# A fourth staging buffer, with the first stage, the router and the last tiles in another order

## The chip, the cores and the metric

The kernel runs on one core of one Trainium2 chip. The metric is the device time of one execution in microseconds (us). Before the change three runs took 547.25 (median), 544.89 and 549.08 us.

## The reference

Tokens x are 4 batches of 512 rows of 512 numbers; a context of 4 x 512 x 128 goes with them. The first half mixes a learned adjacency into x, the second is a mixture of eight ternary experts, of which each token takes two. Cut to what matters:

```
sim = (ctx @ Wq.T) . (ctx @ Wk.T) / (sqrt(32) * 4)            # 512 x 512 per batch
threshold = the 153rd largest of each row of sim              # k = int(512 * 0.3)
A = sigmoid(sim) * (sim >= threshold);  A = (A + A^T) / 2
x = x + (1 - g) * layernorm(x) + g * A
h = layernorm(x);  probs = softmax(h @ router_w.T);  top 2 of 8 experts, weights normalised
for each expert e:  q(v): round v * 127 / max|v| of its row;  w~: weights rounded to -1, 0, 1 by their mean |w|
    y = q(up(q(h)) * relu(gate(q(h)))^2) @ down~[e];  out += combine[:, e] * y
return x + out
```

There are 2048 tokens in 16 tiles of 128 rows, and 24 expert matrices (gate, up, down of 8 experts) of 2 MB each in float32.

## The kernel before, in words

**Weights.** The 24 matrices come in float32 through STAGES = 3 staging buffers in `arena_w` (`load_weights`, L371). ScalarE sums their absolute values (`magnitude`, L720), TensorE sums over the partitions (`weight_sums`, L523), VectorE makes the scale (`weight_scales`), ScalarE or VectorE rounds to int16 (`rounded`, L727 and L936), VectorE clips to bf16 (`clip`, L942). The load of matrix n waits until matrix n - 3 is rounded. Matrices 0 to 17 (experts 2 to 7) go through the three `w_out` tiles to a DRAM tensor `rounded_weights` (GpSimd's queue, L475), and a `w_out` tile is written again only when its store has landed (`target_free`). The last six (experts 0 and 1) are rounded straight into their place, and experts 2 to 7 are read back later.

**First stage.** SyncE's queue brings ctx and x; TensorE makes q, k and the similarities of four batches in two alternating banks, ScalarE copies them to `sim`. VectorE takes mean and variance of x and of each row of `sim` with `bn_stats`, then 1/sqrt by an integer guess and three Newton steps for both together (`inverse_roots`).

**Search.** For each of the 2048 rows (16 tiles) a threshold is searched that fewer than KEEP = 153 entries exceed. The low end of the bracket is mean - 1.0445 deviations with an assumed count of TARGET + 300, the high end mean + 2.1055 deviations with TARGET - 300, TARGET = 148.5. Four times (`count`, L989 to L1011) the line between the ends is cut at the target and the entries above the cut are counted (L1007, 16 tiles each time), the result replacing one end. Beside the counts VectorE does its share of the rounding and clipping. A row whose last count is over 4 away from 148.5 is bad (L1025: square over 16). TensorE sums the bad rows of each tile, and VectorE reads the largest sum into a register (L1034). If it is above zero, a loop over the 16 tiles reads each tile's sum into a register, and for a tile that has a bad row it runs the exact selection: a copy of the tile's 128 x 512 similarities, 20 times the 8 largest (`max`) and 19 times their replacement, each waiting for the one before (L1035 to L1048). The other rows need no more than 8 further values (`thresholds`). ScalarE waits for the end of this (`s_searched` >= 2) before it starts the sigmoids.

**Adjacency.** Batch by batch: VectorE makes thresholds, multiplies the mask in, rounds and clips two matrices and takes statistics and extremes of the finished x rows (`x1_stats`, `x1_ends`). ScalarE does four sigmoids, the finished rows of the batch before (`x1_rows`), one rounding and two magnitudes. TensorE adds x, A and A^T and makes the router's logits.

**Router.** VectorE: statistics, extremes, scales for the quantised rows (`s_ln2`), then the logits, softmax, top 2 (`s_choice`). ScalarE quantises 16 tiles (L805). VectorE clips them all (L1183), then SyncE stores all four batches' rows. TensorE counts ranks (L611 to L618), VectorE makes one-hot tables (`s_hot`), TensorE turns them into token lists (L623), and GpSimd gathers rows by them (L484). Matrices 21 to 23 share one scale step and are rounded by ScalarE one after the other (L727), clipped by VectorE (L942).

**Routed tiles.** 39 tiles of 128 routed rows: transposes, gate and up (16 products, L656), activation (L814 to L1299), transposes, down (8 products, L676), scaling (L832), and an accumulating scatter to `out` (L492), each of which waits for the one before to land. The last tile's order on TensorE is: gate and up of 38, transposes of 37, down of 36, transposes of 38, down of 37, down of 38.

Of the kernel before, what the change touches and what calls it, by code (L numbers as in the profile page):

```python
# [19 lines left out]
P = 128  # L20
# [33 lines left out]
def build(nc, x, ctxT, wqT, wkT, gamma, routerT, gateT, upT, downT, out):  # L54
# [27 lines left out]
    STAGES = 3  # L82
# [14 lines left out]
    with ctx:  # L97
# [10 lines left out]
        w_out = [sb(f"w_out{s}", [P, WLEN], I16) for s in range(STAGES)]  # L108
# [68 lines left out]
        stage = [arena_w[:, stage_at + 2 * s * WLEN:stage_at + 2 * (s + 1) * WLEN].bitcast(F32) for s in range(STAGES)]  # L177
# [45 lines left out]
        slots = carve(3 * PAIRED).bitcast(I32).rearrange("p (n s) -> p n s", n=3)  # L223
        tile_of = carve(PAIRED // 2).bitcast(BF16)
        place_in = carve(PAIRED // 2).bitcast(BF16)
        token_parts = carve(2 * TILES).rearrange("p (n i) -> p n i", n=2)
# [11 lines left out]
        used[0] = at_act  # L238
        place_hot = carve(PAIRED * P // 2).bitcast(BF16).rearrange("p (q n) -> p q n", n=PAIRED)
        tile_hot = carve(PAIRED * TILES // 2).bitcast(BF16).rearrange("p (i n) -> p i n", n=PAIRED)  # L240
        token_hot = carve(PAIRED * TILES).bitcast(BF16).rearrange("p (w i n) -> p w i n", n=PAIRED, w=2)
# [48 lines left out]
        s_clipped = [sem(f"weights_clipped{s}") for s in range(STAGES)]  # L290
        s_kept = [sem(f"rounded_weights_kept{s}") for s in range(STAGES)]
# [28 lines left out]
        together = [(n,) for n in range(STAGES * COUNTS + 1)] + [(13, 14), (15, 16), (17, 18), (19, 20), (21, 22, 23)]  # L320
# [11 lines left out]
        def rounded_int(n):  # L332

            return w_out[n % STAGES][:, :] if n < KEPT else slot_of_matrix(*sequence[n]).bitcast(I16)

        def rounded_bf16(n):

            return w_out[n % STAGES][:, :].bitcast(BF16) if n < KEPT else slot_of_matrix(*sequence[n])

        def target_free(eng, n):  # L340

            if STAGES <= n < KEPT:
                eng.wait_ge(s_kept[n % STAGES], 16 * (n // STAGES))
            if n >= KEPT:
                e, m = sequence[n]
                last = (e * MATS + m) * RT
                if last < TT:
                    eng.wait_ge(s_adj, last + RT)

# [13 lines left out]
        def _(sp):  # L363
# [35 lines left out]
            sp.wait_ge(s_rows_made, 1)  # L399
            for b in range(B):  # L400
                sp.dma_start(rows_dram[b * N:(b + 1) * N, :].rearrange("(t p) r -> p t r", p=P),
                             xq_f[:, b * RT:(b + 1) * RT, :]).then_inc(s_rows_stored, 16)

            def kept(e, m):
                n = sequence.index((e, m))
                sp.wait_ge(s_kept[n % STAGES], 16 * (n // STAGES) + 16)
                return n
# [15 lines left out]
            for s in range(STAGES):  # L423
                sp.wait_ge(s_w8[s], NW // STAGES)
# [18 lines left out]
        def _(pool):  # L443
# [28 lines left out]
            for n in range(KEPT):  # L472
                s = n % STAGES
                pool.wait_ge(s_clipped[s], n // STAGES + 1)
# [33 lines left out]
        def _(pe):  # L508
# [17 lines left out]
            for pair in range(B // 2):  # L526
# [5 lines left out]
                for u in range(2):  # L532
                    b = 2 * pair + u
                    pe.wait_ge(s_qk_copied, 2 * b + 2)
                    for t in range(RT):
                        i = RT * b + t
                        if i >= 2:
                            pe.wait_ge(s_sim_copied, i - 1)
                        nc.tensor.matmul(bank[4 + t % 2][:, :], q_sb[u][:, t * P:(t + 1) * P], k_sb[u],  # L539
                                         start=True, stop=True).then_inc(s_sim, 1)  # L540

            for g in range(STAGES * COUNTS + 1):
# [64 lines left out]
            weight_sums(group(21))  # L607
# [18 lines left out]
            last.then_inc(s_places, 1)  # L626

# [72 lines left out]
            down(i - 2, 0, expert(i - 2))  # L700
            act_T(i, 0)
            down(i - 1, 1, expert(i - 1))
# [4 lines left out]
        def _(act):  # L707
# [7 lines left out]
            def magnitude(n):  # L715

                act.wait_ge(s_w_in[n % STAGES], 16 * (n // STAGES) + 16)
                if n:
                    act.wait_ge(s_abs, n)
                nc.scalar.activation(w_junk[:, :], stage[n % STAGES], ACT.Abs,  # L720
                                     accum_out=abs_part[:, n:n + 1]).then_inc(s_abs, 1)

            def rounded(n):
# [3 lines left out]
                nc.scalar.activation(rounded_int(n), stage[n % STAGES], ACT.Copy,  # L727
                                     scale=wscale[:, n:n + 1]).then_inc(s_w8[n % STAGES], 1)

            def similarities(b):  # L730

                for t in range(RT):
                    act.wait_ge(s_sim, RT * b + t + 1)
                    nc.scalar.mul(sim[:, RT * b + t, :], bank[4 + t % 2][:, :], SIM_SCALE).then_inc(s_sim_copied, 1)

            for pair in range(B // 2):
# [5 lines left out]
                if pair:  # L742
                    magnitude(0)
                similarities(2 * pair + 1)
            magnitude(1)

            for j in range(COUNTS):
                rounded(STAGES * j)
                for n in range(STAGES * j + 2, STAGES * j + 5):
# [40 lines left out]
            for b in range(1, B):  # L790
# [16 lines left out]
            for n in together[group(21)]:  # L807
                rounded(n)
# [45 lines left out]
            scale_y(i - 2, 0)  # L854
            copy_T(i, 0)
            scale_y(i - 1, 1)
# [4 lines left out]
        def _(dve):  # L861
# [46 lines left out]
            def inverse_roots(g):  # L908

                v, y, t, bits = (nw[:, n, g, :] for n in range(4))  # L910
                chain.note(V.tensor_scalar(nw[:, 0, 0, :], var[:, 0, :], EPS, None, ALU.add))
                if g.stop > 1:
                    chain.note(V.tensor_copy(nw[:, 0, 1, :], var[:, 1, :]))
                chain.settle()
                chain(V.tensor_scalar(bits.bitcast(I32), v.bitcast(I32), 1, None, ALU.logical_shift_right))
                chain(V.tensor_scalar(y.bitcast(I32), bits.bitcast(I32), -1.0, float(0x5F3759DF), ALU.mult, ALU.add))
                for r in range(3):
# [3 lines left out]
                    chain(V.tensor_tensor(rstd[:, g, :] if r == 2 else y, y, t, ALU.mult))  # L921
# [10 lines left out]
            def rounded(n):  # L932
# [3 lines left out]
                V.tensor_scalar(rounded_int(n), stage[n % STAGES], wscale[:, n:n + 1], 1.0,  # L936
                                ALU.mult, ALU.min).then_inc(s_w8[n % STAGES], 1)

            def clip(n):

                dve.wait_ge(s_w8[n % STAGES], n // STAGES + 1)
                clipped = V.tensor_scalar(rounded_bf16(n), rounded_int(n), 1.0, -1.0, ALU.min, ALU.max)  # L942
                if n < KEPT:
                    clipped.then_inc(s_clipped[n % STAGES], 1)
# [17 lines left out]
            x_stats(0)  # L962
            x_stats(1)
            sim_stats(0)
# [3 lines left out]
            x_stats(3)  # L968
            weight_scales(0)
            sim_stats(3)  # L970
            chain.restart()
            mean_var(slice(0, 2))
            inverse_roots(slice(0, 2))

            chain.note(V.tensor_scalar(a1[:, :], rstd[:, 0, :], g_rest[:, :], 1.0, ALU.mult, ALU.add))
            chain.note(V.tensor_tensor(nw[:, 0, 0, :], mean[:, 0, :], rstd[:, 0, :], ALU.mult))
            chain(V.tensor_tensor(nw[:, 1, 0, :], var[:, 1, :], rstd[:, 1, :], ALU.mult))
            chain.note(V.tensor_scalar(b1[:, :], nw[:, 0, 0, :], g_rest[:, :], -1.0, ALU.mult, ALU.mult))
# [35 lines left out]
            for j in range(COUNTS):  # L1014

                n = STAGES * j
# [34 lines left out]
            def x1_stats(b):  # L1051

                for i in range(RT * b, RT * b + RT):
                    dve.wait_ge(s_x1, i + 1)
                    chain.note(V.bn_stats(st[:, 0, i, :], x_all[:, i, :]))

# [71 lines left out]
            x1_stats(B - 1)  # L1128
            chain.restart()
            mean_var(slice(0, 1))  # L1130
            inverse_roots(slice(0, 1))
            x1_ends(B - 1)
# [240 lines left out]
```

## Time and profile before

| | |
|---|---|
| median of three runs | 547.25 us |
| the profiled execution | 545.84 us |
| its span | 544.0 us |
| TensorE products busy | 356.2 us (65%) |
| VectorE busy | 434.2 us (80%) |
| ScalarE busy | 362.0 us (67%) |
| mean granted TensorE clock | 0.808 |
| first count of the search | 45.55 us |
| first gather of routed rows | 281.40 us |
| last scatter issued | 534.86 us |

The span runs from the first to the last instruction of the profiled execution; 1.84 us lie around it. Shares of busy time are means over stages in which different engines are the limit, so a stage is read by the waits in it.

### The profile page before, as it was taken

The numbers are of one execution on the slowest core, as the hardware profiler recorded it, in microseconds if no ns is written. First come the engines' busy times: TensorE is split into PE (matmuls) and PEld (weight loads), VectorE is DVE, ScalarE is ACT, GpSimd is POOL, SyncE is SP. The second block draws the span as 40 slices with busy tenths as digits, with TensorE's granted clock in tenths as the row PEclk, the third lists the DMA queues.
The fourth block names the chain that finished last, engine by engine and source line by source line (L and its number), as shares of the span: only waits on it lengthen the run. The fifth ranks groups of instructions, "written<-read, shape, count | busy, mean of one in ns | idle before, by whom it ended". The sixth has DMA issues, their size and how long they took to land.

```text
span 544.0 us, 7775 instructions
## 1 busy us (share of the span) xinstructions
PE 356.2 (65%) x1940; PEld 199.5 (37%) x1940; DVE 434.2 (80%) x1020; ACT 362.0 (67%) x426; POOL 131.4 (24%) x118
## 2 busy tenths in 40 slices
PE   5940000000367696962137999999999999999970
PEld 2310000000145564752133455544545455455430
DVE  6769997989797999738676888878878888888840
ACT  2686467466755958776664777767766777778740
POOL 6000100001010000000022245345544545454221
PEclk9975555555587988965558999999999999999985
DMA  7957999999779976831327866756676454435323
GB/s 254 395 240 269 368 368 426 398 407 411 286 275 380 356 298 236 272 155 39 117 60 268 296 199 133 212 137 212 142 219 144 71 89 69 80 59 75 44 39 39
DMA packets 24659, 116.10 MB, mean 213 GB/s; under 512 B 2928, under 2 KB 5232, under 8 KB 17712
## 3 DMA queue, kind: packets, MB, share of 16 engines
q1 hardware_dynamic: 12288, 76.74, 38.2%
q0 software_dynamic: 10224, 34.71, 25.9%
q10 hardware_dynamic: 2112, 4.19, 2.0%
q8 instruction: 20, 0.33, 0.2%
q14 instruction: 15, 0.12, 0.1%
HBM read 79.81 MB, written 35.83 MB: 213 GB/s over the span
## 4 chain that ended last, share of the span: by engine, by line
PE 37%; DVE 22%; issue 14%; ACT 12%; DMA 10%; POOL 3%; DVEq 0%; POOLq 0%; SPq 0%; ACTq 0%
PE bank L656 15%; PE bank L676 8%; DMA rounded_weights<-w_out 6%; DVE arena L1007 5%; ACT w_junk L720 4%; PE bank L554 3%; DVE w_out L936 3%; PE bank L539 3%; POOL arena L484 2%; DVE w_out L942 2%; ACT arena L805 2%; PE bank L666 2%; DMA arena_w<-upT_in 2%; PE bank L577 1%; ACT arena_w L727 1%
## 5 line engine op out<-in xcount | busy, mean ns | idle before, releaser
L656 PE MATMUL bank<-arena_w,arena 128*128 x624 | 142.6, 382 | 1.7 <-DMA arena_w<-rounded_weights 0.8
L720 ACT ACTIVATE w_junk<-arena_w 128x4096 int8<-128x4096 f32 x24 | 86.7, 3613 | 39.6 <-DMA arena_w<-gateT_in 17.5
L492 POOL DMA_INDIRECT out<-arena,tile_tokens x39 | 69.5, 1782 | 121.7 <-DMA out<-arena,tile_tokens 103.1
L656 PEld LDWEIGHTS bank<-arena_w,arena 128*128 128x128 bf16 x624 | 60.0, 98 | 68.2 <-issue 5.0
L523 PE MATMUL bank<-abs_part,ones_f 128*128 128x1 f32 (+2 forms) x36 | 9.8, 342 | 108.2 <-ACT w_junk L720 78.3
L676 PE MATMUL bank<-arena_w,arena 128*128 x312 | 75.3, 386 | 0.5 <-issue 0.4
L1282 DVE TENSOR_TENSOR arena<-bank,arena 128x512 f32<-128x512 f32 x78 | 53.6, 688 | 27.3 <-ACT arena L818 27.3
L814 ACT ACTIVATE arena<-bank 128x512 f32<-128x512 f32 x78 | 46.6, 598 | 39.0 <-PE bank L656 38.8
L484 POOL DMA_INDIRECT arena<-token_rows,tile_tokens x39 | 42.2, 1083 | 98.8 <-DVEq L1254 77.2
L475 POOL DMA_DIRECT2D rounded_weights<-w_out x18 | 10.5, 586 | 183.9 <-DVE w_out L942 183.7
L818 ACT ACTIVATE arena<-arena 128x512 f32<-128x512 f32 x78 | 49.2, 631 | 2.5
L1289 DVE TENSOR_REDUCE arena<-arena 128x1 f32<-128x1024 f32 x39 | 47.6, 1220 | 4.0
L523 PEld LDWEIGHTS bank<-abs_part,ones_f 128*128 128x128 f32 x36 | 8.7, 298 | 110.8 <-ACT w_junk L720 83.6
L1007 DVE TENSOR_SCALAR_CACHE_REDUCE arena<-arena_w,now 128x512 f32<-128x512 f32 x64 | 44.2, 742 | 0.1
L832 ACT ACTIVATE arena<-bank,arena 128x512 f32<-128x512 f32 x39 | 26.9, 689 | 24.2 <-DMA out<-arena,tile_tokens 18.8
L824 ACT COPY arena<-bank 128x1024 bf16<-128x1024 bf16 x39 | 38.8, 995 | 3.8 <-PE bank L666 3.8
L676 PEld LDWEIGHTS bank<-arena_w,arena 128*128 128x128 bf16 x312 | 29.5, 99 | 29.7 <-issue 3.0
L1293 DVE TENSOR_SCALAR arena<-arena 128x1024 f32<-128x1024 f32 x39 | 29.9, 767 | 1.4
L936 DVE TENSOR_SCALAR w_out<-arena_w,wscale 128x4096 int16<-128x4096 f32 x11 | 25.9, 2351 | 6.0 <-DMA rounded_weights<-w_out 5.5
L727 ACT ACTIVATE w_out<-arena_w,wscale 128x4096 int16<-128x4096 f32 x7 | 25.9, 3705 | 6.6 <-DVE wscale L930 6.6
L554 PE MATMUL bank<-arena 128*128 128x512 f32 x32 | 24.5, 880 | 6.8 <-ACT arena L760 6.8
L1296 DVE TENSOR_SCALAR arena<-arena 128x1024 bf16<-128x1024 f32 x39 | 27.2, 697 | 2.2
(217 smaller groups left out, 597.1 us busy)
## 6 DMA issues: line engine op xcount, KB each, us to landing
rounded_weights<-w_out POOLq DMA_DIRECT2D x18, 1024.0 KB, 10.5
arena_w<-gateT_in SPq DMA_DIRECT2D x8, 2048.0 KB, 9.3
arena_w<-upT_in SPq DMA_DIRECT2D x8, 2048.0 KB, 11.9
arena_w<-downT_in SPq DMA_DIRECT2D x8, 2048.0 KB, 11.6
arena_w<-rounded_weights SPq DMA_DIRECT2D x12, 1024.0 KB, 7.9
arena_w<-rounded_weights SPq DMA_DIRECT2D x12, 512.0 KB, 6.5
arena<-x_in SPq DMA_DIRECT2D x4, 1024.0 KB, 9.4
out<-arena ACTq DMA_DIRECT2D x4, 1024.0 KB, 7.4
```

Source lines behind the costliest of these rows:

```text
L484: pool.indirect_dma_start(xr_f[i % ROWS_AHEAD], None, rows_dram[:, :], bass.IndirectOffsetOnAxis(ap=tile_tokens[:, i:i + 1], axis=0)).then ...
L492: pool.indirect_dma_start(sums[:, :], bass.IndirectOffsetOnAxis(ap=tile_tokens[:, i:i + 1], axis=0), y_sb[i % 2], None, compute_op=ALU.add ...
L554: last = nc.tensor.matmul(bank[2 + t][:, :], diag[b % 2][:, t, :], x_all[:, b * RT + t, :], start=True, stop=False)
L656: last = nc.tensor.matmul(bank[2 * hf + m][:, :], xT[par][:, k, :], slot_w[:, bass.ds(at + (m * WLEN + k * I + hf * 512), 512)], start=(k ...
L676: last = nc.tensor.matmul(bank[6 + par][:, :], aT[par][:, k, :], slot_w[:, bass.ds(at + (2 * WLEN + k * H), H)], start=(k == 0), stop=(k = ...
L720: nc.scalar.activation(w_junk[:, :], stage[n % STAGES], ACT.Abs, accum_out=abs_part[:, n:n + 1]).then_inc(s_abs, 1)
L814: nc.scalar.activation(relu_sb[hf], bank[2 * hf][:, :], ACT.Relu).then_inc(s_act_order, 1)
L818: nc.scalar.activation(sq_sb[hf], relu_sb[hf], ACT.Square).then_inc(s_sq, 1)
L936: V.tensor_scalar(rounded_int(n), stage[n % STAGES], wscale[:, n:n + 1], 1.0, ALU.mult, ALU.min).then_inc(s_w8[n % STAGES], 1)
L1007: chain.note(V.tensor_scalar(junk[i % RT], sim[:, i, :], now[:, 0, i:i + 1], None, ALU.is_gt, ALU.add, accum_out=now[:, 1, i:i + 1]))
L1282: V.tensor_tensor(act_sb[:, hf * 512:(hf + 1) * 512], bank[2 * hf + 1][:, :], sq_sb[hf], ALU.mult).then_inc(s_act, 1)
L1289: chain(V.tensor_reduce(top, act_sb, AX.X, ALU.max, apply_absolute_value=True))
```

## The change

- There are four staging buffers; the load of matrix n waits for the rounding of n - 4 (up to n = 19). The fourth lies over the places of matrices 22 and 23, whose rounding waits until it was used for the last time. `w_out` stays at three tiles.
- First stage: x batches 1 to 3 are loaded after all ctx; similarities use four banks; the magnitude of matrix 0 moves behind all similarities; x's and sim's roots are made apart. x's keeps three Newton steps, sim's has **one**.
- ScalarE's last magnitudes move: 21 behind the last finished rows, 22 and 23 behind the quantised rows. VectorE takes the extremes of the last batch's rows tile by tile, and the logits, their maximum and their exponent go ahead of the quantisation's scales. Rows are clipped and stored by batch, beside the ranks and the tables.
- The one-hot tables lie in `w_out`. The scale step of 21 to 23 comes behind the token lists; VectorE rounds 22 and 23.
- Last tiles: down of 37 and its scaling come before the transposes of 38.

```diff
-    STAGES = 3
+    STAGES = 4
+    OUTS = 3
+    PER_ROUND = 3
...
+        stage_of = [n % STAGES for n in range(20)] + [0, 1, 2, 0]
+        turn_of = [stage_of[:n].count(stage_of[n]) for n in range(NW)]
+        IN_SLOT = STAGES - 1
...
             def load_weights(n):
-                (e, m), s = sequence[n], n % STAGES
-                if n >= STAGES:
-                    sp.wait_ge(s_w8[s], n // STAGES)
+                (e, m), s = sequence[n], stage_of[n]
+                if turn_of[n]:
+                    sp.wait_ge(s_w8[s], turn_of[n])
...
-            load_x(1)
             load_ctx(2)
             load_ctx(3)
+            load_x(1)
+            load_x(2)
             load_weights(0)
-            load_x(2)
+            load_x(3)
             load_weights(1)
-            load_x(3)
...
-            sp.wait_ge(s_rows_made, 1)
             for b in range(B):
+                sp.wait_ge(s_rows_made, b + 1)
...
-            act_T(i, 0)
             down(i - 1, 1, expert(i - 1))
+            act_T(i, 0)
             down(i, 0, expert(i))
...
                 similarities(2 * pair)
-                if pair:
-                    magnitude(0)
                 similarities(2 * pair + 1)
+            magnitude(0)
             magnitude(1)
...
                 rounded(14 + 2 * b)
-                magnitude(15 + 2 * b)
-                magnitude(16 + 2 * b)
+                if b < B - 1:
+                    magnitude(15 + 2 * b)
+                    magnitude(16 + 2 * b)
             nc.scalar.activation(g_rest_exp[:, :], g_sig[:, :], ACT.Exp)
             x1_rows(B - 1)
-            magnitude(23)
+            magnitude(21)
...
-            for n in together[group(21)]:
-                rounded(n)
+            magnitude(22)
+            magnitude(23)
+            rounded(21)
...
-            def inverse_roots(g):
+            def inverse_roots(q, added, steps):
...
-                for r in range(3):
+                for r in range(steps):
                     chain(V.tensor_tensor(t, y, y, ALU.mult))
                     chain(V.tensor_tensor(t, t, v, ALU.mult))
                     chain(V.tensor_scalar(t, t, -0.5, 1.5, ALU.mult, ALU.add))
-                    chain(V.tensor_tensor(rstd[:, g, :] if r == 2 else y, y, t, ALU.mult))
+                    chain(V.tensor_tensor(rstd[:, q, :] if r == steps - 1 else y, y, t, ALU.mult))
...
+            mean_var(slice(0, 1))
+            inverse_roots(0, EPS, 3)
...
+            sim_stats(3)
             weight_scales(0)
...
-            mean_var(slice(0, 2))
-            inverse_roots(slice(0, 2))
+            mean_var(slice(1, 2))
+            inverse_roots(1, 0.0, 1)
...
-            x1_stats(B - 1)
+            x1_stats(B - 1, ends=True)
...
-            for b in range(B):
+            def rows_made(b):
+
                 dve.wait_ge(s_quant, RT * b + RT)
                 tiles = slice(RT * b, RT * b + RT)
-                chain.note(V.tensor_scalar(xq[:, tiles, 0:H], xq_i[:, tiles, 0:H], 127.0, -128.0, ALU.min, ALU.max))
-            chain.settle()
-            V.engine_nop().then_inc(s_rows_made, 1)
...
-            weight_scales(group(21))
+            rows_made(0)
+            rows_made(1)
...
             V.engine_nop().then_inc(s_hot, 1)
+            rows_made(2)
+            rows_made(3)
...
-            for n in together[group(21)]:
-                clip(n)
+            chain.settle()
+            weight_scales(group(21))
+            rounded(22)
...
+            clip(22)
+            rounded(23)
+            clip(23)
+            clip(21)
```

## Rows read from the trace of the kernel before

**Rows 1.** Page, part 1: busy us, share of the span, instructions.

```profile
PE 356.2 (65%) x1940; PEld 199.5 (37%) x1940; DVE 434.2 (80%) x1020; ACT 362.0 (67%) x426; POOL 131.4 (24%) x118
```

**Rows 2.** Stretches: length; busy of PE, PEld, DVE, ACT, POOL; PEclk, DMA, GB/s.

```profile
86.80:111.40 24.60, 1.76 (x6) 1.50 (x6) 20.94 (x53) 15.21 (x9) 1.59 (x3) 0.50 1.01 413
...
188.10:211.80 23.70, 18.63 (x98) 13.21 (x98) 22.02 (x34) 17.64 (x19) 0.61 (x1) 0.86 0.86 324
...
425.00:515.00 90.00, 89.96 (x554) 45.60 (x551) 76.83 (x186) 69.80 (x110) 43.37 (x30) 1.00 0.47 71
```

**Rows 3.** Timeline, first stage: start, us, engine, line, operation, idle before.

```profile
27.18 3.61 ACT L720 ACTIVATE w_junk<-arena_w 128x4096 int8<-128x4096 f32 x1
...
31.29 2.47 DVE L960 BATCH_NORM_STATS2 st<-arena 128x6 f32<-128x512 f32 x4 [2.75 <-DMA arena<-x_in]
...
42.49 0.19 DVE L921 TENSOR_TENSOR rstd<-nw 128x32 f32<-128x32 f32 x1
...
45.55 0.75 DVE L1007 TENSOR_SCALAR_CACHE_REDUCE arena<-arena_w,now 128x512 f32<-128x512 f32 x1
```

**Rows 4.** Groups by line, and the waits in total, around the counts.

```profile
L1007 DVE TENSOR_SCALAR_CACHE_REDUCE arena<-arena_w,now 128x512 f32<-128x512 f32 x64 | 44.2, 742 | 0.1
...
DVE w_out L936 <- DMA rounded_weights<-w_out: 5.5, 2, 3.2
```

**Rows 5.** Timeline of batch 1 of the adjacency stage, and waits.

```profile
160.88 3.62 ACT L720 ACTIVATE w_junk<-arena_w 128x4096 int8<-128x4096 f32 x1 [6.14 <-DMA arena_w<-upT_in]
...
165.34 0.16 DVE L928 TENSOR_SCALAR wmean<-bank 128x2 f32<-128x2 f32 x1 [1.66 <-PE bank L523]
...
DVE st L1055 <- ACT arena L760: 12.5, 6, 8.3
```

**Rows 6.** The timeline around the last batch.

```profile
228.19 3.61 ACT L720 ACTIVATE w_junk<-arena_w 128x4096 int8<-128x4096 f32 x1
...
237.81 1.29 DVE L1055 BATCH_NORM_STATS2 st<-arena 128x6 f32<-128x512 f32 x2 [8.26 <-ACT arena L760]
...
246.34 2.29 DVE L1060 TENSOR_REDUCE x_max<-arena 128x4 f32<-128x2048 f32 x1
```

**Rows 7.** The timeline of the router and of the tables, to the first product.

```profile
253.64 0.31 ACT L801 ACTIVATE w_out<-w_out 128x128 f32<-128x128 f32 x1 [4.50 <-DVE w_out L1155]
...
260.32 0.57 PE L618 MATMUL bank<-m_b,ones_b 128*128 128x8 bf16 x16
...
265.25 0.69 DVE L1183 TENSOR_SCALAR arena<-arena 128x2048 bf16<-128x2048 int16 x1 [2.12 <-ACT arena L805]
...
266.19 0.17 DVE L1191 TENSOR_SCALAR ends_i<-bank 128x8 int32<-128x8 f32 x1 [0.24 <-DVE arena L1183]
...
270.12 10.95 ACT L727 ACTIVATE arena_w<-arena_w,wscale 128x4096 int16<-128x4096 f32 x3 [4.90 <-DVE wscale L930]
...
281.40 1.03 POOL L484 DMA_INDIRECT arena<-token_rows,tile_tokens  x1 [77.17 <-DVEq L1254]
...
292.44 0.69 DVE L1282 TENSOR_TENSOR arena<-bank,arena 128x512 f32<-128x512 f32 x1 [3.42 <-ACT arena L818]
```

**Rows 8.** The chain of waits behind the search: start, us, what.

```profile
136.76 1.10 DVEq L1034
137.85 0.41 issue
138.26 0.23 DVEq L1034
```

**Rows 9.** Instructions of one line: ns min/median/max, first and last start.

```profile
L1082 DVE TENSOR_SCALAR arena<-arena_w,now x16: 479/480/487, 139.9 to 209.7; 128x512 f32<-128x512 f32 x16
...
L1091 DVE MAX8 m<-arena x16: 673/681/690, 141.9 to 211.9; 128x8 f32<-128x512 f32 x16
```

**Rows 10.** The timeline of the last tiles.

```profile
522.77 1.70 POOL L492 DMA_INDIRECT out<-arena,tile_tokens  x1 [4.34 <-ACT arena L832]
...
534.86 1.55 POOL L492 DMA_INDIRECT out<-arena,tile_tokens  x1 [3.59 <-DMA out<-arena,tile_tokens]
```

More of the change, by code:

```diff
@@ L176, in build @@
         stage_at = (EXPERTS_IN * MATS - 2 * STAGES) * WLEN
-        stage = [arena_w[:, stage_at + 2 * s * WLEN:stage_at + 2 * (s + 1) * WLEN].bitcast(F32) for s in range(STAGES)]
+        own_at = [stage_at + 2 * WLEN * ((s + 1) % STAGES) for s in range(STAGES)]
+        stage = [arena_w[:, at:at + 2 * WLEN].bitcast(F32) for at in own_at]
         slot_w = arena_w[:, :]
@@ L423, in _ @@
             for s in range(STAGES):
-                sp.wait_ge(s_w8[s], NW // STAGES)
+                sp.wait_ge(s_w8[s], stage_of.count(s))
             sp.wait_ge(s_xr_in[1], 16)
@@ L1055, in x1_stats @@
                     chain.note(V.bn_stats(st[:, 0, i, :], x_all[:, i, :]))
+                    if ends:
+                        chain.note(V.tensor_reduce(x1_max[:, i:i + 1], x_all[:, i, :], AX.X, ALU.max))
+                        chain.note(V.tensor_reduce(x1_min[:, i:i + 1], x_all[:, i, :], AX.X, ALU.min))
             def x1_ends(b):
@@ L1127, in _ @@
             V.engine_nop().then_inc(s_down_in, 32)
-            x1_stats(B - 1)
+            x1_stats(B - 1, ends=True)
             chain.restart()
             mean_var(slice(0, 1))
-            inverse_roots(slice(0, 1))
-            x1_ends(B - 1)
+            inverse_roots(0, EPS, 3)
             chain.restart()
             a_ln2 = rstd[:, 0, :]
+            dve.wait_ge(s_logits, TT)
+            for s in range(OUTS):
+                dve.wait_ge(s_kept[s], 16 * (KEPT // OUTS))
+            flat = lambda n: rt[:, n, :, :].rearrange("p t e -> p (t e)")
+            logits = bank[0][:, 0:TT * E].rearrange("p (t e) -> p t e", e=E)
+            wide = lambda v: v.unsqueeze(2).to_broadcast([P, TT, E])
+            e_wide = iota_e[:, :].unsqueeze(1).to_broadcast([P, TT, E])
+            red = small
+            chain(V.tensor_tensor(rt[:, 0, :, :], logits, wide(a_ln2), ALU.mult))
+            chain(V.tensor_reduce(red[:, 0, :], rt[:, 0, :, :], AX.X, ALU.max))
+            V.tensor_tensor(rt[:, 1, :, :], rt[:, 0, :, :], wide(red[:, 0, :]), ALU.subtract).then_inc(s_rmax, 1)
             chain.note(V.tensor_tensor(x1_max[:, :], x1_max[:, :], mean[:, 0, :], ALU.subtract))
@@ L1179, in _ @@
                 chain.note(V.tensor_copy(xq_f[:, :, CHOSEN + c], red[:, 5 + c, :]))
-            for b in range(B):
+            def rows_made(b):
                 dve.wait_ge(s_quant, RT * b + RT)
                 tiles = slice(RT * b, RT * b + RT)
-                chain.note(V.tensor_scalar(xq[:, tiles, 0:H], xq_i[:, tiles, 0:H], 127.0, -128.0, ALU.min, ALU.max))
-            chain.settle()
-            V.engine_nop().then_inc(s_rows_made, 1)
-            for b in range(B):
-                dve.wait_ge(s_x1_stored[b], 16)
+                V.tensor_scalar(xq[:, tiles, 0:H], xq_i[:, tiles, 0:H], 127.0, -128.0,
+                                ALU.min, ALU.max).then_inc(s_rows_made, 1)
             dve.wait_ge(s_rank, 1)
@@ L1229, in _ @@
             V.engine_nop().then_inc(s_hot, 1)
+            rows_made(2)
+            rows_made(3)
+            for b in range(B):
+                dve.wait_ge(s_x1_stored[b], 16)
             chain.note(V.tensor_copy(ends_i[:, 0, :], end))
```

131 lines of the change are left out of this document (63 added, 68 removed).

## The prediction

> **What bounds the kernel now.** Page, part 1 first: no engine is busy throughout, VectorE 80%, TensorE 65%, ScalarE 67% [rows 1]. So I read the stretches next. In a count round (86.8 to 111.4) VectorE is busy 20.9 of 24.6 us and the DMA queues are full at 413 GB/s. In a batch of the adjacency stage VectorE has 22.0 of 23.7 us. In the routed tiles TensorE has 89.96 of 90.0 us at full clock, and that is more than 40% of the span [rows 2]. Then the waits and timelines show what each stage waits for. The first count comes at 45.55, behind x's last batch, which VectorE waits for until 31.29, and a chain of small operations of 0.19 us [rows 3]. In the search the only long waits are for two stores, 5.5 us in all [rows 4]. ScalarE loses 6.14 us to a weight load in batch 1, of which only 1.66 us reach VectorE [rows 5]. Before the last batch's statistics VectorE stands idle for 8.26 us [rows 6].
>
> **First stage.** x's batch 3 now has 4 MB of loads ahead of it where 5 MB lay before, and magnitude 0 (3.61 us, 27.18) no longer stands between the similarities of batches 2 and 3 [rows 3]. VectorE, with 19.8 us of statistics, becomes the limit until about 31. x's own statistics and roots then take 22 small operations (0.21 us from start to start, 4.7 us) ahead of sim's last batch, where 2.75 us of waiting and part of the shared chain stood; sim's roots lose eight operations (1.8 us). Walked through in order, the first count comes at 44.0: **gain 1.5** (bounds 0 and 3.5).
>
> **Counts.** 64 counts of 0.742 [rows 4] stay. A fourth buffer moves each load one matrix earlier. But a load is still issued at each rounding, so from the second round on the same bytes stand in the queues at the same distance from VectorE's work, and the stores, which still have three tiles, wait behind them as before. ScalarE's magnitudes come sooner and nobody is waiting for them. **Gain 0**; bounds: all 5.5 us of store waits go, or as much is added.
>
> **Adjacency.** ScalarE's 6.14 us wait goes, since load 16 is issued at the rounding of 12 and not of 13. VectorE then follows at its own pace: of its waits between 140 and 230 (1.66, the 4.2 that are left of 12.5 when the 8.26 are taken off, and some 1.6 for clips) I take 4.5 as gone [rows 5, 6]. Two magnitudes (3.61 and 0.19 each, 7.6 us, from 228.19) leave ScalarE's way to the last rows, so the 8.26 go as well: sooner is not possible, as VectorE is not free before. From there (237.81) to the exponent of the shifted logits (253.64) it was 15.8 us. Now four tiles of statistics with two extremes, a quarter of 2.27 each (1.8 per tile, 7.3), 4.5 for the roots and 0.95 for the logits are 12.8: 3.0 less [rows 6, 7]. **Gain 4.5 + 8.3 + 3.0 = 15.8** (bounds 9 and 20). The moved magnitudes land on ScalarE behind the quantised rows, where it was to wait for its scale until 270.12 anyway [rows 7].
>
> **Router.** The scales for the rows now stand between the logits' maximum and the choice: +2.0. The ranks are ready at 260.32 + 0.57 and VectorE took them at 266.19: -5.3. Two clips of rows ahead of the tables: 2 x 0.69 = +1.3; the scale step leaves: -0.35. SyncE's queue issues the four stores in two pairs; the last is issued some 1 us after the last clip and may land 1 us behind the token lists, which delays the gather. Behind the lists VectorE now has the scale step, two roundings of 2.35, the constants and three clips, 13.3 us, where it had 8.6; TensorE reaches the first product's half in 11.1 and ScalarE its square in 12.4. So the first product of VectorE is 1.3 late, which covers the late gather. **Gain 1.0** on the way to 292.44 [rows 7] (bounds -4 and 4).
>
> **Routed tiles.** The loop is TensorE's and is not touched: 0, with 3 us either way for how reloads and scatters meet [rows 2]. **Last tiles.** Down of 37 goes ahead, so its rows are ready 5 us sooner, but the scatters wait for each other: 522.77, then 5.15 and 5.15 (the distance before 534.86) gives 533.07. **Gain 1.8** [rows 10].
>
> Together 1.5 + 0 + 15.8 + 1.0 + 1.8 = 20.1.
>
> **The part that is small in the diff and decides.** One Newton step in place of three leaves the deviation too small, most by 0.17%. The ends of the bracket shift by that, and so every cut of the search. Four cuts reach a window of eight counts, 145 to 152; a single row of 2048 outside it opens the exact branch. That branch did not run before: between the register read and the next work there are 2 us [rows 8]. I went through the search in float32 arithmetic on the reference's inputs. With three steps no row is bad; the worst five are 3.5 away from 148.5. With one step row 1940 (tile 15) is: mean 0.0180, deviation 0.1541, guess 1.0309 of the true root, after a step 1.0309 x (1.5 - 0.5 x 1.0309^2) = 0.99855. The first cut is 0.0180 + 0.5305 x 0.1541 x 0.99855 = 0.09965 with 161 above it, then 144, 146 and 153, one over the window (with three steps: 159, 145, 151, 146). The nearest entry to a cut that could turn a count is 4.4e-6 off; noise of 3e-5 of the values changes nothing, 1e-4 sometimes does. The inputs are those of the trace: routing worked out from them ends experts after 4, 9, 14 and 18 tiles, and the reloads that wait for these ends stand behind those tiles.
>
> Its price: sixteen register reads. One took 1.10 + 0.41 + 0.23 us [rows 8] and 0.2 for branches, with the loop's own step 2.2: 16 x 2.2 = 35. By the Trainium skill (DMA: Bandwidth & Descriptors, latency and other measured facts) such a load has a floor of about 0.6 us; by that the sum would be 8 us less; the row's 1.10 is taken. Bounds: 1.3 each (21) and 2.6 (42). The tile's body: 20 `max` of 0.68 = 13.6 [rows 9]; 19 replacements, an operation that the trace lacks, between 0.48, an operation with one input [rows 9], and two passes of a `max`, 1.36: 9 and 26. I take the count's 0.742 [rows 4], as it too compares and writes a row of 512: 14. With 41 semaphore waits of 0.04 and three small ends: 30 (bounds 25 and 42). Together **65, bounds 46 and 84**. All of it is on the path: behind VectorE here wait ScalarE's sigmoids (`s_searched`), TensorE's products with `diag`, and through the roundings SyncE's loads and GpSimd's stores. What ScalarE has ahead, rounding 12 and magnitude 14, is done anyway. Nothing that the branch gives time to was late afterwards.
>
> The profiled execution took 545.84. 545.84 - 20.1 + 65 = 590.7; the median of the runs stands 1.4 above it: **592**.
>
> **Rivals.** (1) *No row is bad.* The point from which it decides is a ratio of 0.99862 in place of 0.99855 for row 1940, or similarities that differ from mine by over some 5e-5. Then 547.25 - 20.1 = **527**, with 20 us gone: faster. For it: the margin of the ratio is narrow. Against: the ratio follows from one integer step and float32 steps that leave no such play, and float32 products would have to be off by 3e-5. Chance 0.13. (2) *More tiles are bad*, each 30 more: **622**. Against: only one row passes 3.5 in my working. Chance 0.04. (3) *The fourth buffer crowds the stores*: loads and stores share 413 GB/s [rows 2], two more store waits of 3 us and no gain in the adjacency stage's wait: with the branch **603**. That lies in the range; chance 0.08 of the forecast's 0.82. Without the branch and with half the gains: **537**, in (1)'s chance but for 0.01.
>
> **How the numbers follow.** One tile bad: 0.82; (2) 0.04; (1) 0.13, something within 1% 0.01. Inside the first, the gain is 10 to 28 and the branch 46 to 84, which gives 565 to 621 if all ends meet; 573 to 612 leaves out the corners, some 0.05. With the 0.18 of the other cases hardly less than 0.2 is left out. 1% (5.5 us) is about what a measurement can tell here: faster 0.13, same 0.02, slower 0.85.
>
> **What would show it.** Behind the read at L1034: sixteen more register reads, twenty `max` and nineteen replacements, sixty us in which the other engines are idle; without them rival 1 holds and this forecast is wrong by 65 us. For the rest: first count near 44, no wait of 6 us before magnitude 16, no 8 us before the last statistics, store waits in rounds 3 and 4 of 5 to 6 us, last two scatters 5.15 apart.

## The result, and the profile after

The changed kernel took **576.32 us** (median; 571.52 to 583.46) against 547.55 us for the kernel before on the same chip: a ratio of 1.0495, 95% interval 1.0443 to 1.0546. It is slower by 4.4 to 5.5%. Some executions of a kernel come out slower than its others, so ratios, and medians called undisturbed below, are taken without those over 1.5% above its fastest. The forecast was 592 us, 573 to 612, with 0.85 for slower. The profiled execution took 579.3 us, its span is 577.6 us (before: 545.84 and 544.0).

The page of the changed kernel, parts 1 and 2 (forty slices of 14.44 us):

```profile
span 577.6 us, 7977 instructions
PE 351.7 (61%) x1940; PEld 197.1 (34%) x1940; DVE 470.1 (81%) x1102; ACT 355.1 (61%) x424; POOL 131.9 (23%) x118
...
PE   6910000000000689769613789999999999999970
PEld 2400000000000356447513345555444455555430
DVE  4889996993199999998888888888787888888860
ACT  2687557485000567595686477777676777878750
...
DMA  5998999999100099881604496675777544535242
GB/s 174 386 418 343 368 394 409 382 384 408 77 0 0 16 397 407 323 311 74 220 5 144 151 375 196 145 211 126 198 187 198 107 73 78 84 56 83 38 56 37
```

Counted from one, slices 11 to 13 are new: ScalarE at zero, TensorE at zero as in the counts ahead of them, and the DMA queues at 77, then 0 and 0 GB/s. VectorE is at 3 and 1 in slices 10 and 11 and busy again in 12 and 13. Something runs on VectorE's side alone, with all others behind it. The waits of the changed kernel (us in total, times, longest) have it as one long wait on TensorE and one on ScalarE:

```profile
PE bank L565 <- DVEq L1085: 43.4, 1, 43.4
ACT arena L765 <- DVEq L1060: 43.2, 1, 43.2
```

L1060 is the release behind the exact branch, L1085 the one behind the first diagonals. The chain of waits (start, us, what; DVEq is VectorE's sequencer, here with the register reads and the steps of the loop) names the work:

```profile
134.41 0.18 DVE bad L1036
...
135.74 1.01 DVEq L1045
136.79 0.22 DVEq L1045
137.39 0.63 DVEq L1048
138.06 0.20 DVEq L1048
138.95 0.33 DVEq L1048
139.31 0.18 DVEq L1048
...
152.99 0.30 DVEq L1048
154.16 0.30 DVEq L1048
155.33 0.30 DVEq L1048
156.14 0.44 DVE arena L1050
156.60 0.71 DVE m L1052
157.33 0.77 DVE arena L1054 x2
```

The read at L1045 is that of [rows 8]. Behind it, before, came the next stage's work. Now a loop of sixteen reads follows (L1048), and in its last turn the body of tile 15. The first read of a turn starts 1.17 us after that of the turn before (152.99, 154.16, 155.33), in place of the 2.2 of the forecast. VectorE's timeline (start, us, engine, line, operation, idle before) shows the body and its end:

```profile
156.60 0.69 DVE L1052 MAX8 m<-arena 128x8 f32<-128x512 f32 x1
157.33 0.09 DVE L1054 MATCH_VALUE_LOAD arena<-m,arena 128x8 f32 x1
157.41 0.68 DVE L1054 MATCH_REPLACE8 arena<-m,arena 128x512 f32<-128x512 f32 x1
158.12 0.70 DVE L1052 MAX8 m<-arena 128x8 f32<-128x512 f32 x1
...
187.08 0.88 DVE L1082 TENSOR_SCALAR arena<-ident_f,a 128x128 f32<-128x128 f32 x4 [0.40 <-DVE place L1058]
```

A pair of max and replacement takes 1.52 us (156.60 to 158.12). The body ends at 186.7, and the first diagonal starts at 187.08. In the kernel before, the same two marks lay 3.45 us apart:

```profile
135.43 0.17 DVE L1025 TENSOR_SCALAR bad<-bad 128x16 f32<-128x16 f32 x1
...
138.88 0.87 DVE L1068 TENSOR_SCALAR arena<-ident_f,a 128x128 f32<-128x128 f32 x4 [2.32 <-issue]
```

Cut at five marks, the two profiled executions differ as follows. The marks are the first count, the last of the three operations on `bad`, the first diagonal, the exponent of the shifted logits and VectorE's first product.

| stretch | before | after | difference | forecast |
|---|---|---|---|---|
| start to first count | 45.55 | 44.91 | -0.6 | -1.5 |
| first count to `bad` | 89.88 | 89.50 | -0.4 | 0 |
| `bad` to first diagonal | 3.45 | 52.67 | +49.2 | +65 |
| diagonal to exponent | 114.76 | 102.08 | -12.7 | -15.8 |
| exponent to first product | 38.80 | 37.79 | -1.0 | -1.0 |
| first product to end | 251.56 | 250.65 | -0.9 | -1.8 |
| span | 544.0 | 577.6 | +33.6 | +44.9 |

The medians differ by 28.8 and not 33.6, because the profiled execution of after took 3.0 us over its median and that of before 1.7 under it.

### The profile page after: what moved, and what is told of

Same layout as the page of the kernel before. It is cut to its first block, busy times and chain, and to the rows that moved or that the text cites. A ratio compares the mean times of both kernels' runs of the same rounds, so it can differ in the third digit from the quotient of the medians.

```text
span 577.6 us, 7977 instructions
## 1 busy us (share of the span) xinstructions
PE 351.7 (61%) x1940; PEld 197.1 (34%) x1940; DVE 470.1 (81%) x1102; ACT 355.1 (61%) x424; POOL 131.9 (23%) x118
## 4 chain that ended last, share of the span: by engine, by line
PE 33%; DVE 28%; issue 14%; DMA 10%; ACT 5%; POOL 4%; DVEq 2%; POOLq 0%; SPq 0%; ACTq 0%
PE bank L667 14%; PE bank L687 7%; DVE arena L1018 6%; DMA rounded_weights<-w_out 3%; PE bank L565 3%; DMA arena<-x_in 3%; DVE w_out L945 3%; POOL arena L493 3%; DVE arena L1054 3%; DVE m L1052 2%; DVE w_out L951 2%; DMA out<-arena,tile_tokens 2%; PE bank L677 2%; ACT w_junk L731 2%; POOL out L501 2%
## 5 line engine op out<-in xcount | busy, mean ns | idle before, releaser
L501 POOL DMA_INDIRECT out<-arena,tile_tokens x39 | 68.0, 1742 | 122.3 <-DMA out<-arena,tile_tokens 101.4
L493 POOL DMA_INDIRECT arena<-token_rows,tile_tokens x39 | 44.4, 1138 | 86.2 <-DMA token_rows<-arena 66.5
L484 POOL DMA_DIRECT2D rounded_weights<-w_out x18 | 10.4, 581 | 228.9 <-DVE w_out L951 228.7
L830 ACT ACTIVATE arena<-arena 128x512 f32<-128x512 f32 x78 | 49.2, 631 | 2.5
L765 ACT ACTIVATE arena<-arena_w 128x512 f32<-128x512 f32 x16 | 8.7, 615 | 44.4 <-DVEq L1060 43.2
```

Of the source, the lines that this page charges most:

```text
L493: pool.indirect_dma_start(xr_f[i % ROWS_AHEAD], None, rows_dram[:, :], bass.IndirectOffsetOnAxis(ap=tile_tokens[:, i:i + 1], axis=0)).then ...
L501: pool.indirect_dma_start(sums[:, :], bass.IndirectOffsetOnAxis(ap=tile_tokens[:, i:i + 1], axis=0), y_sb[i % 2], None, compute_op=ALU.add ...
L830: nc.scalar.activation(sq_sb[hf], relu_sb[hf], ACT.Square).then_inc(s_sq, 1)
```

## The experiments

Eleven kernels ran on three chips; the kernel before took 546.4 to 549.6 us beside them. The theory: the exact branch is the whole loss (theory A). The rivals: the pause in VectorE's other work gives the adjacency stage a head start, so that closing the branch returns less (B), or the fourth buffer or the order costs the time (C).

**e1_three_steps.** The branch is shut by numerics alone.

```diff
-            inverse_roots(1, 0.0, 1)
+            inverse_roots(1, 0.0, 3)
```

> The kernel after the change with three Newton steps for the root of the similarities in place of one; all the rest of the change stays, and all work is computed. Theory A (the opened branch is the whole loss): worked out from the reference's inputs no row is bad, so the loop of register reads, the max and the replacements are gone; of the 49.2 us that the stretch from the last squares of bad to the next diagonal is longer than before all go, and two steps of four small operations (8 x 0.21 = 1.7 us) come: 576.3 - 49.2 + 1.7 = 528.8, that is 18 to 19 us under the kernel before. Rival B (the pause feeds the adjacency stage): part of the 12.7 us that this stage is shorter came only because loads and ScalarE caught up while VectorE was in the branch; without the pause up to half of it is lost again, 535. Rival C (the fourth buffer or the order of the queues costs the time, and the branch only covers it): 545 or more.

Measured 528.99 us (526.87 to 530.80), ratio 0.9717 (0.9654 to 0.9781). The loop, the max and the replacements are gone, and `bad` to diagonal is 2.87 us. Theory A said 528.8. C has fallen.

**e2_before_one_step.** The opposite: the kernel before with one Newton step for sim.

```diff
+                sim_v, sim_y, sim_t, _ = (nw[:, n, 1, :] for n in range(4))
                 for r in range(3):
+                    if r and g.stop > 1:
+                        g = slice(0, 1)
+                        v, y, t, bits = (nw[:, n, g, :] for n in range(4))
                     chain(V.tensor_tensor(t, y, y, ALU.mult))
...
+                    if r == 0 and g.stop > 1:
+                        chain(V.tensor_copy(rstd[:, 1, :], sim_y))
```

> The kernel before with nothing changed but the root of the similarities: one Newton step, then its value is taken; the steps of x stay three. All work is computed. Theory A: row 1940 becomes bad as in the changed kernel, the branch opens with sixteen reads at 1.2 us and one tile's body of 31 us: 547.5 + 49 = 596 to 597, less up to 2 us for the steps left out (the two roots share their instructions, so only narrower instructions are saved, and one copy is added). If the pause feeds the stage behind it (rival B), ScalarE's wait of 6.1 us before magnitude 16 and the wait of 8.3 us before the last statistics shrink, and it comes out at 585 to 590. Rival C (the branch is not the loss): 547.

Measured 601.9 us (594.8 to 602.8), ratio 1.1006 (1.0889 to 1.1124): 55.5 more, where 49 were expected. In its trace `bad` to diagonal is 52.46 us, 49.0 more, as in the changed kernel. Another 3.5 lie between the first count and `bad`, 1.7 in the adjacency stage and 1.9 behind the first product. ScalarE's long wait for a load (6.7 us) did not shrink, and VectorE's wait of 8.3 before the last statistics is there as before. B, which gave 585 to 590, has fallen here. The step alone, in the otherwise unchanged kernel, opens the branch and costs what it costs in the changed one.

**e3_scaled.** One Newton step stays, and the bracket's constants make up for its shortfall.

```diff
-    MIDDLE, REACH, EXCESS = 0.5305, 1.575, 300.0
+    MIDDLE, REACH, EXCESS = 0.5305 * 1.0008, 1.575 * 1.0008, 300.0
```

> The kernel after the change with its one Newton step, but the two constants of the search's bracket, 0.5305 and 1.575, times 1.0008, which makes good half of the shortfall of the deviation. Worked out from the inputs no row is then bad. No instruction is added or left out outside the branch. Theory A: 576.3 - 49.2 = 527.1, and 1.7 us under the kernel with three steps. Rival B: 532 to 534. Rival C: 545 or more.

Measured 530.66 us, ratio 0.9749 (0.9681 to 0.9817); 527.1 was expected, and 528.0 to 532.6 were the runs. That it should be 1.7 us faster than e1 cannot be seen between runs of this spread.

**g3_scaled_little.** The same constants times 1.0001.

> The kernel after the change with its one Newton step, the two constants of the bracket times 1.0001. The deviation of row 1940 is then 0.99865 of the true one. The forecast put the deciding point at 0.99862, 0.00007 above the 0.99855 of the kernel after, so no row is bad: 527 to 529. If the working had the row or the point wrong, the branch opens as before: 576.

Measured 530.32 us, ratio 0.9673 (0.9372 to 0.9974; two runs), with `bad` to diagonal at 3.14 us. A shift of the bracket by 0.0001 of itself shuts the branch, as the deciding point of the forecast demands.

**e4_empty_loop.** e3 with a condition that always holds, so that the loop runs without any body.

```diff
-            with dve.If(any_bad > 0):
+            with dve.If(any_bad > -1):
```

> The kernel of the scaled bracket (no bad row) with the outer condition always true: the loop over sixteen tiles runs with its sixteen register reads and sixteen inner conditions, and no tile's body. It measures the reads by themselves. By the trace of the changed kernel (1.25 + 15 x 1.17 = 18.8 us, and the entry) the time is that of the scaled bracket + 19: 546. By the price in the forecast, 2.2 us per read, it is + 35: 562. If the stage behind has slack that the pause fills, + 15 or less.

Measured 547.36 us (540.01 to 552.45, ten runs), ratio 0.9960 (0.9901 to 1.0018). The undisturbed median is 543.1, which is 12.4 over the 530.66 of e3; the spans of the two profiled executions, 542.8 and 526.3, differ by 16.5. VectorE's timeline of e4:

```profile
133.98 0.17 DVE L1036 TENSOR_SCALAR bad<-bad 128x16 f32<-128x16 f32 x1
...
134.95 0.16 DVE L1040 TENSOR_REDUCE flags_i<-bank 128x1 int32<-128x16 f32 x1
156.31 0.87 DVE L1082 TENSOR_SCALAR arena<-ident_f,a 128x128 f32<-128x128 f32 x4 [21.20 <-issue]
```

`bad` to diagonal is 22.33 us against 2.82 in e3: 19.5 for the loop. The kernel after has 52.67, so the body is 30.3. The profiled adjacency stage was 3.0 shorter than e3's, and that makes 16.5 of the spans out of 19.5. The forecast's 35 for the reads has fallen. The 12.4 of the medians would fit the expected case in which the stage behind takes some of the pause (15 or less), but the other runs do not show that stage shorter behind a pause: in g1 it took 101.37 us, and VectorE is idle for only 2.5 us of it in e4 and 5.3 in e3. Where the rest of the difference lies is not shown; the price of the loop is read from the stretch, not from the medians.

**g1_reads_alone.** e4 without the inner condition and the body.

```diff
                     tile_bad = dve.value_load(flags_i[0:1, bass.ds(i, 1)], min_val=0, max_val=P)
-                    with dve.If(tile_bad > 0):
...
```

> As the kernel with the empty loop (scaled bracket, no bad row, outer condition always true), but the inner condition and the tile's body are left out of the loop too: sixteen turns with a register read each and nothing else. With the condition a turn took 1.17 us (0.30 and 0.18 of it the read as the trace lists it). Theory 1 (the read is small, and branches and the loop's own step make up the turn): 0.7 us per turn, the stretch from the last squares of bad to the next diagonal 22.3 - 7.5 = 15 us. Theory 2 (the forecast's: the read itself costs most of the turn, its latency being hidden from the listing): 1.1 us per turn, 21 us.

Measured 545.04 us (undisturbed median 544.8), ratio 0.9923 (0.9879 to 0.9967). The stretch from `bad` to the diagonal is 18.96 us, between the 15 and the 21 expected: both missed. The chain of waits of g1:

```profile
135.07 0.94 DVEq L1045
...
136.56 0.68 DVEq L1048
137.97 0.56 DVEq L1048
139.21 0.30 DVEq L1048
140.18 0.30 DVEq L1048
...
151.88 0.30 DVEq L1048
152.71 0.88 DVE arena L1071 x4
```

A turn takes 0.97 us (139.21 to 140.18), so the inner condition is 0.20 of the 1.17. The listing gives 0.52 of a turn to the read's line (0.30, 0.04 and 0.18 us) and the other 0.45 to the loop's line and to issue; whether the listing holds the whole latency of the read stays open. The entry of 0.94 us belongs to the read ahead of the loop, and those of the first turns shrink to 0.30.

**e5_window_seven.** A narrower window makes five tiles bad.

```diff
-            V.tensor_scalar(bad[:, :], bad[:, :], 16.0, None, ALU.is_gt).then_inc(s_searched, 1)
+            V.tensor_scalar(bad[:, :], bad[:, :], 9.0, None, ALU.is_gt).then_inc(s_searched, 1)
```

> The kernel after the change with its one Newton step, but a row counts as bad where its last count is more than 3 (not 4) from 148.5. Worked out from the inputs seven rows in five tiles (3, 4, 6, 8 and 15) are then bad, so the body runs five times in place of once. Theory A: each further tile costs what the first did in the trace, 30.7 us, and nothing hides any of it: 576.3 + 4 x 30.6 = 699. Rival: part of a body overlaps the next turn's read: 4 x 28, 688. If the rows worked out are wrong, some other multiple of 30.

Measured 704.96 us, where 699 was expected, ratio 1.2858 (1.2685 to 1.3031). The groups by line of e5's branch (xcount, busy us, mean ns, idle before):

```profile
L1052 DVE MAX8 m<-arena 128x8 f32<-128x512 f32 x100 | 69.5, 695 | 3.4
L1054 DVE MATCH_REPLACE8 arena<-m,arena 128x512 f32<-128x512 f32 x95 | 64.1, 675 | 0.0
L1054 DVE MATCH_VALUE_LOAD arena<-m,arena 128x8 f32 x95 | 8.7, 92 | 3.3
```

A hundred max are five bodies of twenty: the tiles worked out were right in number. Their places fit too: the body's copy (L1050) starts 1.4, 2.6, 2.6 and 8.4 us after the end of the body before it, and with 1.17 us for each turn that is passed over these are tiles one, two, two and seven further on, as from 3 to 4, 6, 8 and 15. `bad` to diagonal is 175.78 us, 123.1 over the kernel after, which is 30.8 for each further tile. Nothing overlaps.

The other four take the gains apart. Their base is **f0_two_steps**, the change with `inverse_roots(1, 0.0, 2)`.

> The kernel after the change with two Newton steps for the similarities' root: worked out from the inputs the deviation is then right to some millionths and no row is bad, so the branch stays shut. It is the base for the three kernels beside it. Both theories give one step (four small operations, 0.84 us) less than with three steps, which measured 529.0: 528.2, and the ratio to the kernel before 0.970. If the slope of the search needed the third step (rows bad again), 575.

Measured 527.65 us, ratio 0.9681 (0.9615 to 0.9747), with 2.74 us from `bad` to diagonal: one step more than in the change is enough.

**f1_magnitudes_back.**

```diff
-                if b < B - 1:
-                    magnitude(15 + 2 * b)
-                    magnitude(16 + 2 * b)
+                magnitude(15 + 2 * b)
+                magnitude(16 + 2 * b)
...
-            magnitude(21)
+            magnitude(23)
...
-            magnitude(22)
-            magnitude(23)
```

> As the kernel with two steps, but ScalarE's magnitudes 21 and 22 stand ahead of the last batch's rows of x1 again (and 23 right behind them), as in the kernel before; the fourth buffer and all else stay. Theory A (the forecast's term of 8.3 us is those two magnitudes): VectorE again waits 7 to 8 us before the last batch's statistics, the exponent comes that much later, 536. Rival: the wait was ScalarE's load wait of 6.1 us in batch 1, carried on, and the fourth buffer removes it by itself: + 1 to 2, 530.

Measured 535.01 us, ratio 0.9778 (0.9724 to 0.9832): 7.4 more than f0. First the timeline row of VectorE before the last batch's statistics in f0, then that in f1:

```profile
219.56 0.69 DVE L1066 BATCH_NORM_STATS2 st<-arena 128x6 f32<-128x512 f32 x1 [0.86 <-ACT arena L770]
```

```profile
231.27 0.70 DVE L1063 BATCH_NORM_STATS2 st<-arena 128x6 f32<-128x512 f32 x1 [8.26 <-ACT arena L770]
```

The wait is 8.26 us again, as in [rows 6]. With the fourth buffer in place it still comes back, so it belongs to the magnitudes.

**f2_three_buffers.** Three buffers in turn, the new order kept.

```diff
-    STAGES = 4
+    STAGES = 3
...
-        stage_of = [n % STAGES for n in range(20)] + [0, 1, 2, 0]
+        stage_of = [n % STAGES for n in range(NW)]
...
-                else:
-                    eng.wait_ge(s_w8[IN_SLOT], stage_of.count(IN_SLOT))
```

> As the kernel with two steps, but three staging buffers in turn, as in the kernel before; the new order of the loads, magnitudes, router and last tiles stays, and the tables stay in the memory of finished weights. The forecast gave the fourth buffer 4.5 us, all in the adjacency stage: 532.7, with ScalarE's wait of 6 us for load 16 back in batch 1. Rival: since the two magnitudes are out of the way, ScalarE has room and VectorE sets the pace, so the fourth buffer is worth 0 to 1 us: 528 to 529. Second rival (the buffer crowds the stores in the counts): faster than with four, 525.

Measured 532.92 us, ratio 0.9727 (0.9658 to 0.9797). The undisturbed median is 531.2: 3.6 more than f0, where the forecast had 4.5. The intervals overlap, so the time does not settle the size, but the waits from 136 to 232 show where it is. First those of f2:

```profile
DVE st L1064 <- ACT arena L768: 5.1, 4, 1.7
...
ACT w_junk L729 <- DMA arena_w<-upT_in: 6.0, 1, 6.0
```

And those of f0:

```profile
DVE st L1066 <- ACT arena L770: 1.4, 2, 0.9
...
ACT w_out L738 <- DMA rounded_weights<-w_out: 6.4, 1, 6.4
```

ScalarE's wait for a load (6.14 in [rows 5]) is back with three buffers. With four it is gone. ScalarE's 6.4 us for a store end at 132.9 in f0, before the stage begins, and no wait of VectorE in this list goes back to them: VectorE's waits for finished rows fall from 5.1 to 1.4. From the diagonal to the exponent it takes 107.0 us with three buffers and 98.5 with four, and VectorE is idle for 11.8 and 3.6 us of it. In the counts the two do not differ (first count to `bad`: 87.74 and 87.34, with store waits of 3.2 and 2.8), so no crowding shows.

**f3_old_end.** The old order of the last tiles.

```diff
-            down(i - 1, 1, expert(i - 1))
             act_T(i, 0)
+            down(i - 1, 1, expert(i - 1))
...
-            scale_y(i - 1, 1)
             copy_T(i, 0)
+            scale_y(i - 1, 1)
```

> As the kernel with two steps, but the last tile's transposition stands ahead of the product down of tile 37 again on TensorE, and its copy ahead of the scaling on ScalarE, as in the kernel before. The forecast gave this order 1.8 us: 530.0. By the two traces the stretch from the first product to the last scatter differed by 0.95: 529.1. The last three scatters are 5.2 and 5.2 us apart with the old order by the rows of before at their mean, and 4.7 and 4.9 with the new; rival: nothing, as the scatters wait for each other.

Measured 530.86 us (undisturbed median 528.0), ratio 0.9667 (0.9596 to 0.9739): against f0's 527.65 and 0.9681 the times say nothing either way. The timeline of GpSimd does. First the last three scatters of f0, then those of f3:

```profile
506.08 1.67 POOL L501 DMA_INDIRECT out<-arena,tile_tokens  x1 [4.34 <-ACT arena L844]
511.05 1.55 POOL L501 DMA_INDIRECT out<-arena,tile_tokens  x1 [3.30 <-DMA out<-arena,tile_tokens]
516.42 1.55 POOL L501 DMA_INDIRECT out<-arena,tile_tokens  x1 [3.81 <-DMA out<-arena,tile_tokens]
```

```profile
510.19 1.71 POOL L501 DMA_INDIRECT out<-arena,tile_tokens  x1 [4.34 <-ACT arena L844]
517.88 1.55 POOL L501 DMA_INDIRECT out<-arena,tile_tokens  x1 [5.98 <-ACT arena L844]
522.72 1.55 POOL L501 DMA_INDIRECT out<-arena,tile_tokens  x1 [3.28 <-DMA out<-arena,tile_tokens]
```

The last two distances are 4.97 and 5.37 with the new order, 7.69 and 4.84 with the old: 2.2 us. The 5.2 and 5.2 expected for the old order missed. One pair of traces could not carry this, but the other kernels agree: the two distances together are 12.1 and 12.6 us in the kernel before and in e2, with the old order, and 9.6 to 10.4 in the nine others with the new. In the old order the last scatter but one waits for ScalarE's scaling, in the new one for the scatter ahead of it.

## Why the prediction was right, and where it was off

**The branch.** The mechanism held: the single Newton step opens the branch, one tile runs the body, in the loop's last turn (tile 15), and the other engines wait for all of it. e1 and e2 show it from both sides, g3 shows how narrow the margin is, and e5 that the list of bad tiles was right. That it is one row, and row 1940, no trace can show; it rests on the forecast's arithmetic. Rivals 1 and 2 did not happen. What rival 1 describes is what e1, e3, f0 and g3 do, at 528 to 531 in place of its 527.

**Its price was too high:** 65 was forecast and 49.2 came in the stretch. Whole times are less sharp: the medians of e1, e3 and f0, taken on other chips, lie 45.7 to 48.7 us under the changed kernel's, and their ratios 41 to 45 us of the kernel before, while e2 lost 55.5. The body was right: 30 forecast, 30.3 by e4 and 30.8 by e5. Taking the count's 0.742 for the unknown replacement fitted, since its two entries take 0.77; from bounds of 0.48 and 1.36 that was a lucky choice as much as a reasoned one. The term that failed is the sixteen reads: 35 forecast, 19.5 measured, which is below even the lower bound of 21. The single read of [rows 8], 1.10 + 0.41 + 0.23, was taken sixteen times, but it is a first read. In the loop a read is listed with 0.30 and 0.18, and a turn is 1.17. By the Trainium skill (DMA: Bandwidth & Descriptors, latency and other measured facts) a register load has a floor of some 0.6 us. The 0.30 + 0.04 + 0.18 of a read listed in the loop is 0.52 us, a little under it and half of the row's 1.10, though the listing may not hold the whole read; the sum by the page, 8 us less, would have been closer to the 576.3 measured. In the profiled pair the forecast is 11.3 us too high: 15.8 for the branch, less 4.5 that the other stretches gained less than forecast. In the medians it is 15.7, as the two profiled executions lie 4.7 further apart than the medians do. That 15.7 is also the size of the term's error is chance.

**The gains.** Over the ten kernels with four buffers the first count came at 43.8 to 45.3, at 44.6 in the mean, against 45.55 before and 45.32 in e2: a gain of 0.7 to 0.9, where 1.5 was forecast. In the kernel after VectorE still waited 1.46 us for x's batch 3, until 29.92, where the forecast had VectorE itself as the limit. The counts gained nothing, as forecast; their store waits changed from 2.8 to 8.7 us between executions of near-equal kernels. The adjacency term was 15.8 in the forecast and 12.7 in the pair of profiles. That difference is not the pause. The stage took 102.08, 97.44, 101.37 and 101.46 us behind an open branch (after, e4, g1, e5), and 98.15, 100.45, 98.47, 98.92 and 101.28 behind a shut one (e1, e3, f0, g3, f3). The means are 100.6 and 99.5, less apart than the runs of one group. Against 114.76 before, the mean of all nine gives 14.8. VectorE is busy for 94.9 to 95.1 us of the stage in each of the nine and idle for 2.5 to 7.0; before it was busy for 96.4 and idle for 18.4. So the gain is VectorE's idle time, and a pause ahead of the stage can give back no more than what is left of it. Of the gain's parts, the two magnitudes cost 8.26 us of waiting in f1 and 7.4 in its time (forecast 8.3), and the fourth buffer 3.6 us in f2's time (forecast 4.5). In the stage itself f1 is 9.7 and f2 8.5 longer than f0, together more than the stage gained, so the split is not sharp. The last, from the last batch's statistics to the exponent, was 13.6 (275.58 to 289.16) and not 12.8: four tiles with their waits took 8.0 in place of 7.3, and one of them waited 0.52 for ScalarE.

**Router and last tiles.** From the exponent to the first product it took 37.7 to 38.2 us in all kernels with the change, against 38.80: 1.0 in the profiled pair, as forecast. That is the sum alone; its parts, from -5.3 to +2.0, were not taken apart. The last tiles gained 2.2 in the scatters' distances (f3), 1.8 forecast. In the whole stretch from the first product to the end this drowns: that took 248.4 to 255.3 us over the ten kernels with the change and the new end, 251.8 in the mean, against 251.56 before.

Rival 3, stores crowded by the fourth buffer, finds nothing for it in f2. With the branch shut the change is worth 14 to 18 us (ratios 0.967 to 0.975 of 547.25), a little less than the 20.1 of the sum; its sign and order were right.

## What to carry to other kernels

A guard that never fires in the profile is not free of cost: before numerics ahead of it are made cheaper, run the arithmetic on the real inputs and price the branch as if it opened. Here two steps of four small operations were left out, worth 1.7 us by their count and too little for any run to show, and 49 were paid. Price a loop by a turn of a loop, not by the one read in front of it. And split a change with parts of both signs: with two Newton steps (527.65 us, 0.9681 of before) the rest of this one is 2.5 to 3.9% faster than the kernel before.

## What the hardware showed that was not expected

- The first register read takes longer than those that follow: 1.01, 0.63 and 0.33 us for the entries at L1045, of the first turn and of the second in the kernel after, then 0.30 to 0.33 each; 0.94, 0.68, 0.56 and 0.30 in g1. Why is not shown.
- A replacement of eight values in 128x512 is two entries, 0.09 and 0.68 us (mean of 95: 92 and 675 ns), as long as a max of the same tile (695 ns).
- The stage behind the branch took no less time for it (100.6 us in the mean against 99.5 behind a shut branch, single executions 97.4 to 102.1), though ScalarE and TensorE had stood idle for 43 us (169 in e5) and the loads had all landed: VectorE, busy for 95 of these microseconds in every kernel with four buffers and the magnitudes moved, sets its pace.
